# A mixture-of-experts tail interleaved with the last attention batch

## The diff under test

Tiles are no longer in the order of the experts' numbers but in slots, and an expert's slot follows its count of rows from the first three batches (most rows first). A first table, built in pair 6 of the last batch, names 16 full tiles of these rows; these run right after the last attention unit. The last batch's output projection, gate, routing and scatter are steps between these tiles: output after tiles 1 and 3 (VectorE), norms after 4 and 5, turns at 5 and 6, logits at 7, ranks and places at 9, scatter after 9 and 10, and a second table for the other 23 tiles after 10 to 12. Weights are loaded by slot, the expert's number being read from the first table, and are converted two pieces a tile over tiles 0 to 13; slot 0 is converted in the last pair as before. The buffers of the transposed rows and of the split hidden values become single, and the PSUM banks of the tiles move. In the last batch the routing of the batch before comes earlier.

```diff
+EARLY = 16
+def slots_for(t):
+
+    return next((s for s in range(1, E) if t < -(-17 * s // 8)), E) if t < EARLY else E
...
+    def load(self, sp, t):
+        if t >= X_RING:
+            sp.wait_ge(self.row_added, (t - X_RING + 1) * 16)
+        at = sp.value_load(self.rows_at[0:1, t:t + 1], min_val=0, max_val=E * REGION - P)
+        sp.dma_start(self.x_in[:, t % X_RING], self.T["rows"][bass.ds(at, P), :]).then_inc(self.row_loaded[t % X_RING], 16)
...
+    def pick(self, dve, t):
+        if t == 0:
+            dve.wait_ge(self.all_picked, 3)
+            dve.wait_ge(self.first_table, 4)
+            self.owner_reg = [dve.alloc_register(f"owner{i}") for i in range(5)]
+        dve.reg_load(self.owner_reg[t % 5], self.owner[0:1, t:t + 1])
+        if t >= NOW_RING:
+            dve.wait_ge(self.gelu_done, 2 * (t - NOW_RING) + 2)
+        dve.tensor_copy(self.now[:, t % NOW_RING], self.pick_all[:].rearrange("p e c -> p (e c)")
+                        [:, bass.ds(self.owner_of(dve, t) * PICKED, PICKED)]).then_inc(self.picked, 1)
...
+    def fc1_ready(self, pe, t):
+        pe.wait_ge(self.x_lo_done, t + 1)
+        if t < EARLY:
+            pe.wait_ge(self.W.lo_done, slots_for(t) * PIECES - 2)
...
+    def first_product(self, pe):
+        at = self.address(pe, 0)
+        self.fc1_ready(pe, 0)
+        for half in range(2):
+            for f in range(4):
+                h = self.fc1_part(pe, 0, at, half, f)
+            h.then_inc(self.h_ready, 1)
+        return at
+
+    def half_tile(self, pe, t, half, at, at_next):
+
+        if at_next is not None and half == 0:
+            self.fc1_ready(pe, t + 1)
+        if half == 0 and t <= EARLY:
+            pe.wait_ge(self.W.lo_done, slots_for(t) * PIECES)
+        pe.wait_ge(self.hid_done, 2 * t + half + 1)
+        for f in range(4):
+            if at_next is not None:
+                h = self.fc1_part(pe, t + 1, at_next, half, f)
+            used = self.fc2_part(pe, t, at, half, f)
+        if at_next is not None:
+            h.then_inc(self.h_ready, 1)
+        used.then_inc(self.hid_used, 1)
...
+    GATE_TURN, LOGITS, GAP_EXP, RANKS, PLACE = (5, 6), 7, 8, 9, 9
+    STEP = {"logits": ((4, 3), (3, 6)), "top": ((5, 0), (4, 0)), "index": ((5, 1), (4, 1)), "gap": ((5, 3), (4, 2)),
+            "gap_exp": ((5, 5), (4, 5)), "chosen": ((5, 5), (4, 4)), "both": ((5, 6), (4, 5)), "share": ((6, 1), (4, 6)),
+            "mix": ((6, 3), (4, 7)), "rank": ((7, 4), (5, 4)), "rows": ((7, 6), (5, 5))}
+
+    def step(name, b):
+        return STEP[name][b == LAST]
...
+        sp.wait_ge(X.first_table, 4)
+        owners = [X.expert_of(sp, slot) for slot in range(E)]
+        for i in range(PIECES):
+            W.load(sp, 0, owners[0], i)
         sp.wait_ge(proj_ready, PAIRS * CHUNKS)
         for i in range(PIECES):
-            W.load(sp, 1, i)
+            W.load(sp, 1, owners[1], i)
+        sp.wait_ge(sorted_rows, LAST * 2 * NT * 16)
+        for t in range(X_RING):
+            X.load(sp, t)
+        sp.wait_ge(acc_set, LAST * 16)
+        X.load_bias(sp)
         for i in range(PIECES):
             sp.wait_ge(W.lo_done, i + 1)
-            W.load(sp, 4, i)
+            W.load(sp, 4, owners[4], i)
         sp.wait_ge(pv_done, UNITS_ALL)
-        for e in (2, 3):
+        for slot in (2, 3):
             for i in range(PIECES):
-                W.load(sp, e, i)
+                W.load(sp, slot, owners[slot], i)
+        for t in range(X_RING, X_RING + 2):
+            X.load(sp, t)
+        for i in range(PIECES):
+            sp.wait_ge(W.lo_done, PIECES + i + 1)
+            W.load(sp, 5, owners[5], i)
         accumulator(LAST)
+        for t in range(X_RING + 2, X_RING + 7):
+            X.load(sp, t)
+        for i in range(PIECES):
+            sp.wait_ge(W.lo_done, 4 * PIECES + i + 1)
+            W.load(sp, 6, owners[6], i)
+        for t in range(X_RING + 7, X_RING + 9):
+            X.load(sp, t)
+        for i in range(PIECES):
+            sp.wait_ge(W.lo_done, 5 * PIECES + i + 1)
+            W.load(sp, 7, owners[7], i)
+        for t in range(X_RING + 9, EARLY):
+            X.load(sp, t)
+        sp.wait_ge(X.later_table, 3)
+        sp.wait_ge(sorted_rows, B * 2 * NT * 16)
+        for t in range(EARLY, TILES):
+            X.load(sp, t)
+        sp.wait_ge(X.row_added, TILES * 16)
...
+        pool.wait_ge(acc_cleared, 16)
+        pool.wait_ge(acc_set, LAST * 16)
+        for t in range(TILES):
+            if t == EARLY:
+                pool.wait_ge(acc_set, B * 16)
+            X.add_rows(pool, t)
+            if t == 2:
+                gate_root(LAST)
+            if SCATTER_AT <= t < SCATTER_AT + 2:
+                for i in range(NT):
+                    scatter(LAST, (t - SCATTER_AT) * 2 + i // 2, i % 2)
+            if t + 1 < TILES:
+                pool.wait_ge(X.row_added, (t + 1) * 16)
 
...
+                    if u == UNITS_ALL - 4:
+                        act.activation(X.warm_gelu[:], X.warm_gelu[:], ACT.Gelu_apprx_tanh)
+                    if u == UNITS_ALL - 2:
+                        X.x_hi(act, 0)
+                        X.x_hi(act, 1)
...
+        X.gelu(act, 0, 0)
         attn_hi(PAIRS - 1)
+        for t in range(TILES):
+            X.gelu(act, t, 1)
+            if t + 2 < TILES:
+                X.x_hi(act, t + 2)
+            if t < 2 * (E - 1):
+                slot, first = 1 + t // 2, t % 2 * 2
+                if slot == 2 and first == 0:
+                    act.wait_ge(y_ready, out_no(LAST, OUT_TAIL, 1) + 1)
+                if slot == E - 1 and first == 0:
+                    act.wait_ge(logits_ready, B)
+                W.hi(act, slot, first)
+            if t + 1 < TILES:
+                X.gelu(act, t + 1, 0)
+            if t in GATE_TURN:
+                gate_copy(LAST, GATE_TURN.index(t))
+            if t == GAP_EXP:
+                gap_of(LAST)
+            if t < 2 * (E - 1):
+                W.hi(act, slot, first + 1)
...
+        def tile_table(at, count, scratch):
+
+            a, b, c = count * (E - 1), 4 * count * (E - 1), 4 * count * (E - 1) + 3 * count
+            passed = scratch[:, 0:a].rearrange("p (t s) -> p t s", s=E - 1)
+            stepped = scratch[:, a:b].rearrange("p (w t s) -> p w t s", w=3, s=E - 1)
+            sums = scratch[:, b:c].rearrange("p (w t) -> p w t", w=3)
+            numbers, expert, gone = X.tile_no[:, 0:count], X.expert_f[:, 0:count], X.gone[:, 0:count]
+            link(dve.tensor_tensor(passed, numbers.unsqueeze(2).broadcast_to([P, count, E - 1]),
+                                   run_end[:, 0:E - 1].unsqueeze(1).broadcast_to([P, count, E - 1]), ALU.is_ge))
+            for w in range(3):
+                ins = dve.tensor_tensor(stepped[:, w], passed, X.steps[:, w].unsqueeze(1).broadcast_to([P, count, E - 1]), ALU.mult)
+            link(ins)
+            for w in range(3):
+                ins = dve.tensor_reduce(sums[:, w], stepped[:, w], AX.X, ALU.add)
+            link(ins)
+            dve.tensor_scalar(expert, sums[:, 2], by_slot[:, 1, 0:1], None, ALU.add)
+            link(dve.tensor_tensor(gone, numbers, sums[:, 1], ALU.subtract))
+            link(dve.tensor_scalar(gone, gone, X.offset[:, 0:1], float(P), ALU.add, ALU.mult))
+            done = X.later_table if at else X.first_table
+            t = slice(at, at + count)
+            dve.scalar_tensor_tensor(out=X.rows_at[:, t], in0=expert, scalar=float(REGION), in1=gone,
+                                     op0=ALU.mult, op1=ALU.add).then_inc(done, 1)
+            dve.tensor_copy(X.owner[:, t], expert).then_inc(done, 1)
+            dve.tensor_scalar(X.weights_at[:, t], sums[:, 0], float(2 * KD * F), None, ALU.mult).then_inc(done, 1)
...
+        def first_tiles(part):
+            free = T["w_even"][:, 0]
+            compared, other = (free[:, i * E * E:(i + 1) * E * E].rearrange("p (a b) -> p a b", b=E) for i in range(2))
+            if part == 0:
+                X.pick_all_of(dve)
+                dve.wait_ge(X.tile_const, 2)
+                dve.memset(X.steps[:, 0], 1.0)
+                dve.memset(X.offset[:], 0.0)
+                link(dve.tensor_tensor(X.counted[:], filled[:], region[:], ALU.subtract))
+                link(dve.scalar_tensor_tensor(out=X.key[:], in0=X.counted[:], scalar=float(E), in1=expert_no[:],
+                                              op0=ALU.mult, op1=ALU.subtract))
+            if part == 1:
+                link(dve.tensor_tensor(compared, X.key[:].unsqueeze(1).broadcast_to(square),
+                                       X.key[:].unsqueeze(2).broadcast_to(square), ALU.is_gt))
+                link(dve.tensor_reduce(X.slot_of[:], compared, AX.X, ALU.add))
+                link(dve.tensor_tensor(onehot[:], X.slot_of[:].unsqueeze(1).broadcast_to(square),
+                                       expert_no[:].unsqueeze(2).broadcast_to(square), ALU.is_equal))
+            if part == 2:
+                link(dve.tensor_copy(X.count_i[:], X.counted[:]))
```

(158 more changed lines are left out.)

493 lines of the change are left out of this document (169 added, 324 removed).

## The computation

```python
# x [4, 512, 256], ctx [4, 1024, 256]; 16 heads of 64; 8 experts, hidden 1024, two of them for each token
x = x + cross_attention(layernorm(x), ctx)          # clip at 11, softmax, output projection
xf = layernorm(x).reshape(-1, 256)                  # 2048 tokens
logits = xf @ Wg
top_vals, top_idx = top_k(logits, 2)
comb = one_hot(top_idx) weighted by softmax(top_vals) * alpha
out = 0
for e in range(8):
    hdn = layernorm(xf, ln_w[e], ln_b[e])
    a = gelu(hdn @ fc1_w[e] + fc1_b[e])             # 256 -> 1024
    y = a @ fc2_w[e] + fc2_b[e]                     # 1024 -> 256
    out = out + y * comb[:, e]
return x + out
```

## The kernel as it stood

| | |
|---|---|
| median, lowest, highest of 3 runs | 1036.11, 1034.88, 1037.17 us |
| profiled execution, its span | 1037.69 us, 1035.6 us |
| mean granted TensorE clock | 0.966 |
| TensorE busy | 927.2 us (90%) |
| VectorE busy | 896.8 us (87%) |
| ScalarE busy | 805.7 us (78%) |
| GpSimd busy | 162.6 us (16%) |
| chain that ended last | VectorE 47%, TensorE 35%, ScalarE 8% |

### Profiler output for the unedited kernel

The page is one execution under the profiler, slowest core; times in us unless marked ns, Lnnn a source line. Parts: engine busy times, 40 slices in busy tenths (PEclk is TensorE's granted clock), DMA queues, the critical chain, the costliest instruction groups (busy, mean ns, idle before and its releaser), DMA issues.

```text
span 1035.6 us, 32629 instructions
## 1 busy us (share of the span) xinstructions
PE 927.2 (90%) x13118; PEld 658.6 (64%) x13118; DVE 896.8 (87%) x1623; ACT 805.7 (78%) x1277; POOL 162.6 (16%) x163
## 2 busy tenths in 40 slices
PE   3989999999899999989999999999525999999995
PEld 2566567676667766656676666766323777777773
DVE  6899999999999999999999999999866976666664
ACT  5788898988888898898889889888536866666662
POOL 3020000001200005120000420000241232232322
PEclk9999999999999999999999999999756999999998
DMA  8700000370000045000005500002574423223331
GB/s 278 188 2 2 3 2 2 82 188 22 3 2 2 2 136 138 22 2 2 2 2 159 136 22 2 2 2 83 191 264 153 98 46 48 48 46 48 49 43 22
DMA packets 52368, 65.89 MB, mean 64 GB/s; under 512 B 3408, under 2 KB 48224, under 8 KB 52096
## 3 DMA queue, kind: packets, MB, share of 16 engines
q1 hardware_dynamic: 44560, 54.02, 18.2%
q0 software_dynamic: 7232, 9.60, 5.9%
q10 hardware_dynamic: 432, 0.19, 0.1%
HBM read 33.80 MB, written 30.00 MB: 62 GB/s over the span
## 4 chain that ended last, share of the span: by engine, by line
DVE 47%; PE 35%; ACT 8%; issue 5%; POOL 2%; DMA 1%; POOLq 0%; SPq 0%; ACTq 0%; DVEq 0%
DVE space L631 19%; DVE space L626 9%; DVE w L566 7%; PE ps L1378 6%; ACT space L474 4%; PE ps L1369 4%; PE ps L962 3%; PE ps L1371 3%; PE ps L1370 3%; PE ps L1380 3%; PE ps L920 3%; DVE space L639 2%; PE ps L1025 2%; POOL rows_by_expert L405 2%; PE ps L926 1%
## 5 line engine op out<-in xcount | busy, mean ns | idle before, releaser
L631 DVE SCALAR_TENSOR_TENSOR space<-space 128x1024 f16<-128x1024 f16 x256 | 311.4, 1218 | 12.6 <-ACT space L474 11.9
L474 ACT ACTIVATE space<-space 128x1024 f16<-128x1024 f32 x256 | 268.0, 1056 | 65.0 <-DVE space L626 64.4
L467 ACT ACTIVATE space<-ps 128x1024 f32<-128x1024 f32 x256 | 247.8, 1024 | 20.0 <-PE ps L962 19.8
L979 PE MATMUL ps<-w,space 128*128 128x65 f16 x2048 | 201.5, 195 | 6.3 <-DVE space L631 6.3
L981 PE MATMUL ps<-w,space 128*128 128x64 f16 x2048 | 201.5, 193 | 0.2 <-issue 0.2
L983 PE MATMUL ps<-spare,space 128*128 128x65 f16 x2048 | 201.1, 194 | 0.0
L979 PEld LDWEIGHTS ps<-w,space 128*128 128x128 f16 x2048 | 187.6, 98 | 13.3 <-DVE space L631 7.4
L981 PEld LDWEIGHTS ps<-w,space 128*128 128x128 f16 x2048 | 187.0, 99 | 4.6
L962 PE MATMUL ps<-w 64*128 64x512 f16 x1536 | 189.5, 380 | 0.5 <-ACT space L467 0.5
L983 PEld LDWEIGHTS ps<-spare,space 128*128 128x128 f16 x2048 | 187.1, 98 | 0.3 <-issue 0.3
L626 DVE TENSOR_SCALAR space<-space 128x1024 f32<-128x1024 f32 x256 | 165.9, 685 | 5.2 <-ACT space L467 4.4
(11 more groups left out here) (180 smaller groups left out, 1464.2 us busy)
## 6 DMA issues: line engine op xcount, KB each, us to landing
rows_by_expert<-blank SPq DMA_DIRECT2D x32, 530.0 KB, 12.5
w_even<-in_L_ffn_fc_w SPq DMA_DIRECT2D x12, 512.0 KB, 4.4
w_odd<-in_L_ffn_fc_w SPq DMA_DIRECT2D x12, 512.0 KB, 5.6
xf<-rows_by_expert SPq DMA_DIRECT2D x39, 132.5 KB, 2.2
w_even<-in_ctx SPq DMA_DIRECT2D x4, 1024.0 KB, 7.3
space<-in_L_ffn_fc_w SPq DMA_DIRECT2D x8, 512.0 KB, 9.8
x<-in_x SPq DMA_DIRECT2D x4, 512.0 KB, 7.1
space<-in_L_xattn_Wkv SPq DMA_DIRECT2D x2, 1024.0 KB, 14.3
```

Source lines behind the costliest of these rows:

```text
L467: act.activation(expo[:, u % E_RING], ps[:, bank:bank + 2, :].rearrange("p a b -> p (a b)"), ACT.Exp, scale=DH ** -0.5, bias=math.log(LO_S ...
L474: act.activation(p_hi[:, u % P_RING], expo[:, u % E_RING], ACT.Copy, scale=1 / LO_SCALE).then_inc(hi_done, 1)
L631: dve.scalar_tensor_tensor(out=p_lo[:, u % P_RING], in0=p_hi[:, u % P_RING], scalar=-LO_SCALE, in1=expo[:, u % E_RING], op0=ALU.mult, op1= ...
L979: pe.matmul(o_ps(h, n, OW), p_hi[:, slot, w], vals[:, parity, st, h, 0:OW], start=st == 0 and n == 0, stop=False, skip_group_check=True)
```

## Timing with the edit

Faster: a run takes 1.2% less time than it did.

The changed kernel takes 1023.28 us (median of 4 runs, 1022.38 to 1024.54) against 1035.8 us (4 runs): ratio 0.9876, 95% interval 0.9864 to 0.9887, so 12.5 us less. The profiled executions have spans of 1022.3 and 1035.6 us.

A forecast was written before the change was run, and what follows sets the result against it. VectorE was taken to bound the first fourteen tiles; 738 + 6 + 5 for the first product + 112 + 147 + 10 gave 1018 us, with some overlap 1017 us, range 1005 to 1029 us.

The forecast's parts named there:

- Start of the first product: Gap between attention and experts: first product can start near 738 us instead of 790.00, plus 6 us for the early table.
- The delay of attention: Last attention batch: the early table's VectorE operations, 8 us in all, counted as 6 us given back.
- small operations of the first table: Last attention batch: some 45 small VectorE operations at 188 ns each, 8 us, of which 6 counted.
- The first fourteen tiles: Tiles 0 to 13: VectorE needs 6.2 us a tile plus 20 us of chain steps, divided by 0.95: 112 us.
- The rival, a slow TensorE clock: Expert tiles: VectorE bursts drop the clock to 0.50, eight tiles at 11.8 us add 47 us, 1064 us; chance of slower 0.05.
- ScalarE's table loads: First fourteen tiles: one load into the exponential and one back, taken to lie within the 112 us.
- The pace after tile 13 and the tail: After the first fourteen tiles: 25 x 5.89 = 147 us, then 10 us from last product to end, as now.

The follow-up runs named there:

- A control: Changed kernel with products reading the high part of the expert weights in place of the low one, all low parts still converted in full; 1014.85 us, ratio 0.979.

## Afterwards

### Why the prediction was right, and where its steps missed

**The outcome.** 1017 us was forecast, with a range of 1005 to 1029 us, and 1023.3 us measured: faster, in the range, and 6 us too optimistic. The cause of the gain, as forecast, is that expert tiles start before the last batch's routing is done: the first expert product comes at 751.9 us in place of 790.0 us, and 24.8 of these 38.1 us are given back. With the output projection, gate and routing put back ahead of the tiles and everything else of the change kept (the scatter still beside the tiles), the kernel took 1030.2 us. So running them beside the tiles is worth 6.9 us. The rest, 6.4 us against the kernel before on the same chip, that kernel keeps: its first product waits for the routing but for no row of the last batch's scatter and comes 14.6 us earlier, and its first fourteen tiles take 6.0 us more. That second part the prediction did not separate.

**Start of the first product: 744 us forecast, 751.9 us measured.** This step is off by 7.9 us, more than the whole error; the steps behind it missed by 3.5 us the other way. The delay of attention was set at 6 us and is 10.9 us. The price of the small operations of the first table was near (8 us forecast, 7.1 us measured), but only 6 us were counted, without a reason, and nothing of it was hidden: over the last batch's attention VectorE is busy 161.7 of 168.6 us in the kernel before. It is busy 7.7 us longer in the changed one. Left out was that the routing of the third batch has to be finished earlier as well. TensorE computes its logits ahead of attention's own products, and VectorE stands 1.8 us for these; in all it is idle 3.3 us longer. With only these two things added to the kernel before, its last attention unit came 9.7 us later, in an execution that until then was 1.4 us ahead.

A further 2.8 us, put at nothing in the prediction, lie between the last attention product and the first product of the tiles. There ScalarE's table load, a weight conversion, the scaling constants, the scaled rows and the second transpose follow each other:

```profile
745.88 1.28 ACT L801
747.17 0.20 ACT warm_gelu L801
...
749.52 0.16 DVE now L238
749.76 1.51 ACT xf L206 x4
...
751.41 0.66 PE ps L283 x2
```

(The chain of waits of the changed kernel: start, duration, what.) VectorE stands 0.86 us for a weight piece that ScalarE converts behind the table load. The scaling on ScalarE waits for constants that VectorE picks only after that piece, and the second transpose waits for the scaling, as the transposed rows have one buffer only.

**The first fourteen tiles: 112 us forecast, 109.1 us measured.** The size was right, and so were its two parts: with the output projection, gate and routing ahead of the tiles these took 91.5 us (weight pieces and second table included), and those steps between them add 17.6 us. The mechanism was only half right, so that the size came out so well is in part luck. The prediction added up VectorE's work and divided it by 0.95, as if VectorE alone set the pace. When 25 us of VectorE's conversions were taken out, with the products unchanged, the tiles gave back only 9.3 us. Single waits hold a good share. The largest was not in the prediction: ScalarE waits 4.8 us for an output projection that TensorE does half a tile too late. With that projection half a tile earlier the kernel took 1018.6 us, 4.7 us less; 3.7 us of it lie behind the end of attention and are the edit's. Where VectorE is nearly full, in tiles 10 to 14 (36 of 40 us), cutting its bursts in two moved the pauses about: these tiles took 0.7 us less, and the kernel, at 1022.2 us, no clear difference.

**The rival, a slow TensorE clock.** The fear was that VectorE's bursts starve TensorE until its clock falls, put at eight tiles at 0.50 and 47 us. It does occur, at a small scale: after pauses of 2.0 to 3.5 us three half tiles ran at a granted clock of 0.60 to 0.63 and took 4.3 to 4.6 us in place of 2.95 us, about 4.5 us in all; over the fourteen tiles the clock was 0.95. The Trainium skill, page "TensorE: Matmul & The Clock Gate", section "HAM oscillation — how this bites in real kernels", describes this: work that comes in groups with waits between them lets the clock fall, and the next group starts slow. The trace agrees. When the clock was spared by smaller bursts (0.96 in place of 0.92 over 40 us), nearly nothing was gained; VectorE was busy 36 of these 40 us in both kernels.

**ScalarE's table loads** were taken to lie within the 112 us. They are two loads of 1.28 us around one exponential of 0.21 us, with a conversion between them:

```profile
821.67 0.68 ACT L216 ACTIVATE spare<-ps,now 128x128 f32<-128x128 f32 x2
822.37 1.28 ACT L743 ACT_TABLE_LOAD   x1
823.66 0.21 ACT L743 ACTIVATE gap_exp<-gap 128x4 f32<-128x4 f32 x1
823.78 1.04 ACT L125 ACTIVATE space<-w_odd 128x1024 f16<-128x1024 f32 x1
824.83 1.28 ACT L216 ACT_TABLE_LOAD   x1
826.13 1.15 ACT L216 ACTIVATE spare<-ps,now 128x128 f32<-128x128 f32 x4
```

The Trainium skill, page "ScalarE: Activation LUTs", section "What ACT_TABLE_LOAD costs", gives 1283 ns for the load and a drain of about 1380 ns beside it. The load agrees; of the drain this trace shows nothing: ScalarE is busy to within 0.02 us of each load and starts again at its end. What the two loads cost the kernel was not tried.

**The pace after tile 13 and the tail** were forecast at 147 + 10 us and measured at 156.1 us.

### What to carry to other kernels

When a serial chain is laid beside a steady stream, price both ends: how much earlier the stream starts, and how much longer it runs with the chain in it; here 24.9 us against 17.6 us, so seven tenths of the overlap came back as longer tiles. Look next for waits in which an engine in the stream stands for a producer that another engine has queued behind its own half tile; such a wait passes on to the engines behind it, and moving six matmuls by half a tile was worth half as much as the overlap. Extra work on an engine that a stage keeps busy nearly all the time (VectorE in attention, 161.7 of 168.6 us) should be counted in full. Where single waits hold a share, as in the first fourteen tiles, taking work away gives back less than its length. And two executions may differ by a microsecond or more before an edit acts: a gain of that size is read from where the edit begins.

### What the runs showed beyond this

TensorE's steady tiles seem to be bound in part by its own instruction queue. When the products read the high part of the weights twice, with the same 13118 matmuls, weight loads and VectorE work, the later tiles took 5.59 us in place of 5.90 us and the kernel 8.4 us less. The span holds 32155 instructions in place of 32779. The difference is 624, which is 16 for each of the 39 tiles: one address of a weight slice, computed from a register, for each low part. Spread over these, the 0.31 us of a tile would be an estimated 19 ns for each. But the time is not spread so: nearly all of it (0.28 us) is gained ahead of the end of the first of a tile's eight groups of products, right behind the transpose. That these operations are the cause is inferred from the counts; no run took them away alone, and the second product's operand was read in another form in that run too.

A control decided the reading of another run. The run in which VectorE computed the low parts of the weights for a sixteenth of each piece landed within 2 us of what one theory expected of it, but 8.4 of the 18.5 us that it saved came from this side effect of the way in which its products read the weights.
